# Last norms of an expert layer between the projection steps of the next attention

## What was changed

The barriers after the patch stage and after the first expert layer are taken out. The first is put inside the branches, behind the read of the flag, and the near branch now stands after the far one. The last 32 slots of the first expert layer are called from the first nine projection steps, eight in the first step and three in each later one; each transposing step waits for the norms of its own groups, and the first for the last addition. The first two hidden products are issued one round earlier. The near norm's slots and its two square roots are moved. In three of four batches the second attention takes its tiles in plain order, and turns its four output chunks together; only the last batch keeps the last tile in second place.

```diff
-        STAGES = 4
+        STAGES = 3
...
-            NEAR_AT_STEPS = [0, 1, 3, 4, 5, 6, 7, 10, 11, 13, 14, 15, 16, 17]
+            NEAR_AT_STEPS = [0, 1, 7, 8, 9, 10, 11, 14, 15, 21, 22, 23, 24, 25]
+            NEAR_ROOTS = [5, 19]
...
+                EARLY = -1
...
-                        if norms and s == 0:
+                        if norms and s == EARLY:
                             hidden(0)
                             hidden(1)
...
                def rest():
-                    for s in range(FROM, NSUP + 2 * norms + 1):
+                    for s in range(FROM, NSUP if norms else NSUP + 1):
                         for x in range(E):
...
+                            slot(s, x)
...
-                                if s * E + x - NEAR_AT in (NEAR_AT_STEPS[1] + 1, NEAR_AT_STEPS[8] + 1):
-                                    near_deviation(e, (s * E + x - NEAR_AT) // (NEAR_AT_STEPS[8] + 1))
...
+                        if s * E + x - NEAR_AT in NEAR_ROOTS:
+                            near_deviation(e, NEAR_ROOTS.index(s * E + x - NEAR_AT))
...
         def near_or_far(e, near, far_, norm0=None, norm1=None, norm2=None, after=None):
             beyond = e.value_load(any_far[0:1, 0:1])
-            with e.If(beyond <= 0):
-                near(e)
+            e.drain().then_inc(stage_done, 1)
             with e.If(beyond > 0):
+                e.wait_ge(stage_done, 5 * 2)
                 for k, step in enumerate((norm0, lambda: far_(e), norm1, norm2, after)):
...
+            with e.If(beyond <= 0):
+                e.wait_ge(stage_done, 5 * 2)
+                near(e)
...
-            for j in (0, TPB - 1, *range(1, TPB - 1)):
+            for j in (range(TPB) if i < B - 1 else (0, TPB - 1, *range(1, TPB - 1))):
...
+        NORM_SLOTS = 3
+
+        def norm_slots(slot, n):
+            ready = f0["add_at"] + 2
+            for k in range(ready + (n - 1) * NORM_SLOTS if n else 0, ready + n * NORM_SLOTS):
+                if k < 2 * E0:
+                    slot(len(f0["order"]) + k // E0, k % E0)
...
                 tiles_, k = step_tiles(Y, i, s)
+                first = i * TPB + s * SUP
+                groups = range(first // SUP, (first + k - 1) // SUP + 1)
+                e.wait_ge(S["scaled"], max(2 * f0["order"].index(g) + 2 for g in groups))
+                if n == 0:
+                    e.wait_ge(S["y_added"], len(f0["order"]))
...
-        def a1_vector(e, between):
+        def a1_vector(e, last_norms, between):
             for n, (i, s) in enumerate(STEPS):
+                norm_slots(last_norms, n)
...
-            stage_end(e, 2)
...
-            stage_end(e, 3)
```

More of the change, by code:

```diff
@@ L1281, in between, with slot @@
                         copy_gates(0)
+                def slot(s, x):
+                    n = s * E + x
+                    if live(s) and (norms or n >= 2):
+                        act(n)
+                    if x == GATES_COPY and live(s + 1):
+                        copy_gates(s + 1)
+                    if x == XT_COPY and live(s + LEAD):
+                        copy_xt(s + LEAD)
+                    if x == EXP_AT and live(s + EXP_OF):
+                        exponents(s + EXP_OF)
+                    if norms:
+                        norms_after(s, x)
+                        if s * E + x - NEAR_AT in NEAR_ROOTS:
+                            near_deviation(e, NEAR_ROOTS.index(s * E + x - NEAR_AT))
+                    else:
+                        if x == 6 and ln_live(s + LEAD + 1):
+                            ln_square(e, s + LEAD + 1)
+                        if x == 1 and ln_live(s + LEAD):
+                            ln_deviation(e, s + LEAD)
@@ L1305, in c_scalar @@
-                return between, act, rest
+                            slot(s, x)
+                return between, act, slot, rest
             BEST = 5
@@ L1430, in between, with slot @@
                             gate_step(e, gate_ch, g, step)
+                def slot(s, x):
+                    n = s * E + x
+                    if live(s):
+                        w = pairs(s) * P
+                        if x % QUAD == 0:
+                            q = n // QUAD
+                            e.wait_ge(wb_loaded[q % WB_SLOTS], at[q % WB_SLOTS] + 32 * (q // WB_SLOTS + 1))
+                        e.wait_ge(S["used"], at["used"] + n + 1)
+                        if x == 0:
+                            if s >= 2:
+                                e.wait_ge(S["y_turned"], at["y_turned"] + s - 1)
+                            dst = total[s % 2]
+                        else:
+                            k = s * ADDS + x - 1
+                            if k >= TR:
+                                e.wait_ge(S["summed"], at["summed"] + k - TR + 1)
+                            dst = term[k % TR]
+                        e.scalar_tensor_tensor(out=dst[:, 0:w], in0=out_bank[n % YB][:, 0:w], scalar=bcol(name + "_b2", x),
+                                               in1=wb[n // QUAD % WB_SLOTS][:, x % QUAD, 0:w], op0=ALU.add, op1=ALU.mult
+                                               ).then_inc(S["weighted"], 1)
+                    if x == ADD_AT and live(s - 1):
+                        add_out(s - 1)
+                    if norms:
+                        norms_after(s, x)
+                        if live(s) and s * E + x - NEAR_AT in NEAR_AT_STEPS:
+                            near_norm(e, near_ch, NEAR_AT_STEPS.index(s * E + x - NEAR_AT))
+                    else:
+                        gating_after(s, x)
                 def rest():
@@ L1436, in rest @@
                     e.wait_ge(Z["o_added"], B * SPB)
-                  for s in range(FROM, NSUP + 1 + 2 * norms):
+                  for s in range(FROM, NSUP if norms else NSUP + 1):
                       for x in range(E):
[L1439 to L1466, removed]
+                          slot(s, x)
                   ends["dve"] = at["dve"] + gate_ch.n
-                return between, rest
+                return between, slot, rest
             def set_places(e):
@@ L1491, in c_gpsimd @@
                             ln_centre(e, s + LEAD + 1)
-            return {"ends": ends, "set_places": set_places, "ready_scale": ready_scale, "c_gpsimd": c_gpsimd, "c_scalar": c_scalar, "c_vector": c_vector, "c_tensor": c_tensor,
+            return {"ends": ends, "order": ORDER, "add_at": ADD_AT, "set_places": set_places, "ready_scale": ready_scale, "c_gpsimd": c_gpsimd, "c_scalar": c_scalar, "c_vector": c_vector, "c_tensor": c_tensor,
                     "c_sync": c_sync}
@@ L2294, in build @@
         READY_UNIT = TURN_GROUP[1] + 2
-        LAST_GROUP = [(CHUNK_END[i][SPB - 1] + LAGU) // 2 * 2 for i in range(B)]
-        GATES_UNIT = LAST_GROUP[B - 1] + 6
+        LAST_GROUP = (CHUNK_END[B - 1][SPB - 1] + LAGU) // 2 * 2
+        GATES_UNIT = LAST_GROUP + 6
         AHEAD_PERIOD = 8
@@ L2318, in out_turn, with together @@
         def out_turn(i, s):
-            return i * SPB + (s + 1) % SPB
+            return i * SPB + (s if i < B - 1 else (s + 1) % SPB)
+        def together(i):
+            return range(SPB if i < B - 1 else SPB - 1)
         def score_bank(u):
@@ L2488, in a1_tensor @@
                         if u in BATCH_END:
-                            for c in range(SPB - 1):
+                            for c in together(BATCH_END.index(u)):
                                 turn_out(BATCH_END.index(u), c)
-                        if u + LAGU - 2 in LAST_GROUP:
-                            turn_out(LAST_GROUP.index(u + LAGU - 2), SPB - 1)
+                        if u + LAGU - 2 == LAST_GROUP:
+                            turn_out(B - 1, SPB - 1)
                 if n == NU:
@@ L2497, in a1_tensor, with a1_scalar @@
                 between(n)
-        def a1_scalar(e, between, act):
+        def a1_scalar(e, last_norms, between, act):
             for n, (i, s) in enumerate(STEPS):
+                norm_slots(last_norms, n)
                 k = step_tiles(Y, i, s)[1]
@@ L2544, in a1_scalar @@
                                  scale=-1.0).then_inc(Z["f_ready"], 1)
-                if u - 1 in LAST_GROUP:
-                    copy_out(LAST_GROUP.index(u - 1), SPB - 1)
+                if u - 1 == LAST_GROUP:
+                    copy_out(B - 1, SPB - 1)
                 if u in TURN_GROUP:
-                    for c in range(SPB - 1):
+                    for c in together(TURN_GROUP.index(u)):
                         copy_out(TURN_GROUP.index(u), c)
@@ L2619, in a1_vector @@
                     tile_sums(LASTU.index(u - SUMS_LAG))
-                if u - 4 in LAST_GROUP:
-                    add_out(LAST_GROUP.index(u - 4), SPB - 1)
+                if u - 4 == LAST_GROUP:
+                    add_out(B - 1, SPB - 1)
                 if u - 1 in TURN_GROUP:
-                    for c in range(SPB - 1):
+                    for c in together(TURN_GROUP.index(u - 1)):
                         add_out(TURN_GROUP.index(u - 1), c)
@@ L2686, in _ @@
```

(16 more changed lines are left out.)

## What the kernel has to compute

```python
h = _L0_tok_ref(x, ...)                       # 3x3 patches, gated by a small network
h = jnp.concatenate([h, txt], axis=1)
h = h + _L0_attn_ref(_layernorm(h), ...)      # 8 heads, edges among the first 512 rows, own layernorm
h = h + _L0_ffn_ref(_layernorm(h), ...)       # 16 experts, top 2, layernorm of x + moe
h = h + _L1_attn_ref(_layernorm(h), ...)      # one head, softmax over the query axis
h = h + _L1_ffn_ref(_layernorm(h), ...)       # 8 experts, top 2
```

## Where the time went without the edit

| | us |
|---|---|
| median of 3 runs | 1713.8 (1712.1 to 1716.67) |
| the profiled execution | 1714.7 |
| its span in the profile | 1712.9 |
| TensorE (PE) busy | 1521.7 (89%) |
| VectorE (DVE) busy | 1168.9 (68%) |
| ScalarE (ACT) busy | 1023.6 (60%) |
| GpSimd (POOL) busy | 764.4 (45%) |

### Profiler output for the unedited kernel

How to read it: one execution, slowest core, us unless ns; L and a number is a source line. 1 busy time by engine, 2 the same in 40 slices (tenths; PEclk the granted TensorE clock), 3 DMA queues, 4 the chain that set the end, 5 groups by cost and what they waited for, 6 DMA issues and landing times.

```text
span 1712.9 us, 24803 instructions
## 1 busy us (share of the span) xinstructions
PE 1521.7 (89%) x8288; PEld 665.0 (39%) x8288; DVE 1168.9 (68%) x2538; ACT 1023.6 (60%) x1766; POOL 764.4 (45%) x796
## 2 busy tenths in 40 slices
PE   0999977978858899999999598999998999999998
PEld 0666655545532233333333243333333333333333
DVE  4466668887736677778777545666666657588885
ACT  1444445766724587777777434555555655688874
POOL 3756773656504456655656201112214121256555
PEclk9999989998978899999999798999999999999999
DMA  9544011000007455555555000000000002256665
GB/s 233 111 80 81 2 46 55 1 1 1 1 6 169 94 132 124 128 125 126 135 133 132 1 1 0 1 1 1 1 1 1 1 1 51 50 113 130 138 125 121
DMA packets 92180, 113.65 MB, mean 66 GB/s; under 512 B 42808, under 2 KB 48656, under 8 KB 90768
## 3 DMA queue, kind: packets, MB, share of 16 engines
q1 hardware_dynamic: 84664, 107.14, 29.3%
q10 hardware_dynamic: 3288, 4.80, 0.9%
q0 software_dynamic: 4096, 0.07, 0.2%
HBM read 92.92 MB, written 8.78 MB: 59 GB/s over the span
## 4 chain that ended last, share of the span: by engine, by line
PE 51%; issue 17%; DVE 11%; POOL 8%; ACT 6%; DMA 5%; SPq 1%; POOLq 0%; ACTq 0%; DVEq 0%
PE bank L1037 16%; PE bank L1049 15%; PE bank L2428 5%; DMA edge_cells_dram<-edge_one,edge_cell 5%; POOL edge_cells_dram L530 4%; PE bank L2459 3%; DVE a_nm L2614 2%; DVE a_nmax L1943 2%; POOL a_vs L2361 2%; PE bank L1020 2%; PE bank L1729 1%; PE bank L1718 1%; ACT a_prob L1836 1%; ACT f_hid L1249 1%; PE bank L1013 1%
## 5 line engine op out<-in xcount | busy, mean ns | idle before, releaser
L1486 POOL TENSOR_TENSOR f_total<-f_total,f_term 128x512 f32<-128x512 f32 (+1 forms) x286 | 365.8, 1279 | 328.3 <-DVE f_term L1456 312.8
L1249 ACT ACTIVATE f_hid<-bank,bias 128x1024 f32<-128x1024 f32 (+1 forms) x312 | 326.2, 1075 | 88.1 <-PE bank L1037 86.3
L1037 PE MATMUL bank<-f_XT,f_w 64*128 64x512 f32 (+1 forms) x1248 | 313.5, 613 | 25.8 <-ACT f_hid L1249 25.8
L2614 DVE TENSOR_REDUCE a_nm<-bank 128x1 f32<-128x1024 f32 (+5 forms) x220 | 222.2, 1020 | 155.4 <-PE bank L2428 82.5
L2535 ACT ACTIVATE a_prb<-bank,a_nm 128x1024 f32<-128x1024 f32 (+5 forms) x220 | 209.5, 953 | 194.0 <-DVE a_nm L2614 193.1
L1049 PE MATMUL bank<-f_hid,f_w 128*64 128x512 f32 (+1 forms) x1248 | 295.3, 594 | 1.2 <-DVE H L2604 0.8
L1456 DVE SCALAR_TENSOR_TENSOR f_term<-bank,bias,f_wb 128x512 f32<-128x512 f32 (+1 forms) x286 | 205.5, 724 | 109.3 <-PE bank L1049 95.9
L2428 PE MATMUL bank<-a_QT,a_KT 64*128 64x512 f32 (+4 forms) x848 | 213.0, 575 | 29.3 <-ACT a_prb L2535 27.2
L2361 POOL TENSOR_SCALAR a_vs<-Y,a_fc,a_tot 128x64 f32<-128x64 f32 x192 | 73.2, 398 | 325.2 <-DVE a_tot L2595 315.4
L2459 PE MATMUL bank<-a_prb,a_vs 128*64 128x512 f32 (+4 forms) x848 | 184.3, 540 | 1.3 <-POOL a_vs L2361 1.3
L1037 PEld LDWEIGHTS bank<-f_XT,f_w 64*128 64x128 f32 x1248 | 104.4, 187 | 172.3 <-ACT f_hid L1249 87.8
(11 more groups left out here) (304 smaller groups left out, 2079.3 us busy)
## 6 DMA issues: line engine op xcount, KB each, us to landing
f_wb<-f_gates_dram SPq DMA_DIRECT2D x156, 512.0 KB, 6.8
edge_cells_dram<-blank ACTq DMA_DIRECT2D x4, 1024.0 KB, 10.0
img_row<-img_col SPq DMA_DIRECT2D x4, 841.0 KB, 12.7
img_col<-img_col SPq DMA_DIRECT2D x4, 840.8 KB, 8.8
img_row<-img_col SPq DMA_DIRECT2D x4, 826.5 KB, 16.3
img_col<-in_x_dram SPq DMA_DIRECT2D x4, 784.0 KB, 8.3
edge_cells<-edge_cells_dram SPq DMA_DIRECT2D x3, 1024.0 KB, 8.1
out_dram<-H SPq DMA_DIRECT2D x9, 256.0 KB, 10.2
```

Source lines behind the costliest of these rows:

```text
L1037: mm = e.matmul(hidden_bank[n % 2][:, h, 0:w], w1[h * D:(h + 1) * D, x, :], XT[h * D:(h + 1) * D, s * BANK:s * BANK + w], start=True, stop ...
L1249: e.activation(hid[n % HR][:, :, 0:w], hidden_bank[n % 2][:, :, 0:w], func, bias=bcol(name + "_b1", x)).then_inc(S["act_done"], 1)
L1486: e.tensor_tensor(total[s % 2][:, 0:w], total[s % 2][:, 0:w], term[k % TR][:, 0:w], ALU.add).then_inc(S["summed"], 1)
L2614: e.tensor_reduce(nm[t % RT][:, s:s + 1], src, axes, ALU.max, negate=True).then_inc(Z["max_ready"], 1)
```

## Measured

Run time went down by 0.88%.

The changed kernel takes 1699.41 us (median of 6 runs, 1695.06 to 1701.66) against 1712.03 us for the kernel before in the same comparison (1709.77 to 1716.67): a ratio of 0.9912 with a 95% interval of 0.9894 to 0.9929. It is faster, by some 12 to 18 us. The profiled execution took 1695.99 us with a span of 1694.3, so it is one of the quicker ones; its span is 18.6 us shorter than that of before.

What follows compares the result with a forecast made beforehand. TensorE was taken to bound the kernel nearly everywhere, so its idle time counts. The terms 9 + 4 + 1 + 7 + 1 sum to 22 us gained, giving 1692 us, range 1683 to 1703.

Steps and rivals of the forecast that it cites:

- The tail of lone norms at the layer's end: End of first expert layer: projections can begin about 10.5 us earlier, norms mostly hide between steps; 9 us counted.
- The jump over the far branch on entering the first expert layer: Entering the first expert layer: TensorE loses 4.64 us of issue, and falls through with the near branch last; 4 us.
- The value load ahead of the barrier: Value load placed ahead of the barrier: perhaps 1 us more gained.
- The later roots of the near norm: Roots three slots later let VectorE finish first, ending ScalarE's waits for near moments; 7 of 12.5 us counted.
- The early hidden products: Issuing hidden products early gives little, perhaps 1 us, since the second activation still waits for the gating.
- The order of tiles in three batches: Order of tiles in three batches: put at zero.
- The forecast's way to a slower time: In-order VectorE-ScalarE waits cost about 2 us per projection step, outputs turned together stall attention: 1722 us; slower 0.03.

## Looking back

### Why the prediction was partly right

The main cause of the gain is that TensorE no longer stands idle in two places. Between the last addition of the first expert layer and the first projection it waited 10.56 us for the last norms and a barrier, and now waits 0.15. In the first four groups of that layer it waited for the near norm's roots, and the stretch from the first to the 64th weighted product fell by 10.10 us. With the lone norms and their barrier alone put back the kernel took 1704.58 us, and with the near norm's slots alone put back 1707.58, against 1699.41 for the whole change; the second is clear of the noise, the first is at its edge, with the 10.56 us back in its trace. A third gain stands in the traces and was not found in the total: on entering the layer TensorE lost 4.18 us and now loses 0.29.

The forecast was 1692 us within 1683 to 1703, a gain of 22 us; measured are 12.6 us between the medians. The time lies inside the range, 7.4 us above the likeliest case. Point by point:

1. **The tail of lone norms at the layer's end: counted as 9 us, right in kind and nearly in size.** From the 192nd weighted product to the first score it was 90.27 us before and 80.93 to 82.76 in the six builds with the norms between the steps, a gain of 7.4 to 9.3. The norms hide as forecast. What the projections give back is one stall of 1.21 us behind a key copy, in all six, and clock. In four of the six the granted clock fell once more right behind that stall, and their projections took 55.45 to 55.73 us; in the changed kernel and the one with the order and the early products put back it did not, and they took 53.20 and 53.37, against 52.87 before. Four query products just behind the stall show the two levels, first in the changed kernel, then with the order of tiles put back:

```profile
964.25 1.08 PE L2430 MATMUL bank<-a_XT,a1w 64*64 64x512 f32 x4
```

```profile
963.67 1.97 PE L2430 MATMUL bank<-a_XT,a1w 64*64 64x512 f32 x4
```

The first step begins at the low level in all eight traces: in the changed kernel, after TensorE had been idle for 4.74 us, its four key products ran 2.03 us, and those of the next step 1.13. The Trainium skill, "TensorE: Matmul & The Clock Gate" (What's actually happening), says of the array that "the default state is throttled, and activity releases the throttle". The trace agrees with it in these 2.03 and 1.13 us.

2. **The jump over the far branch on entering the first expert layer: counted as 4 us, right in the trace.** The stretch from the first attention's last addition to the layer's first transpose fell from 4.18 to 0.29 us in every one of six builds with the near branch last, and with the old order of branches put back it was 3.75. The Trainium skill, "Runtime: NRT & Kernel Launch" (Instruction fetch mechanics), states that a taken branch to a target outside the instruction window already fetched forces a fetch before work goes on. The traces agree with it: 4.21 us of issue ahead of the first transpose with the jump, none without; that this issue time is a fetch, no row shows. In total the kernel with the old branches took 1699.91 us, no more than the changed one, so that the gain reaches the end is not shown. Its runs had a higher granted clock (0.967 in the mean against 0.964). Each run's span times its mean granted clock, a rough estimate of the span at full clock, is 1639.8 us in the mean against 1635.9. That would fit a gain hidden by the clock, but runs of one kernel spread there by 2 to 3 us.

3. **The value load ahead of the barrier: counted as 1 us, wrong.** The read of the flag left ScalarE's chain behind the barrier and entered GpSimd's ahead of it, and GpSimd is last to arrive because of its 128 indirect writes of the edges. The chain of waits, first before, then after, shows the same two pieces in the other order (the load of the flag takes 0.49 us, the drain at the barrier 1.53), 2.17 us in all before and 2.09 after:

```profile
247.85 1.53 POOLq L184
...
249.41 0.49 ACTq L2225
...
250.02 0.22 ACT n_factors L615
```

```profile
250.35 0.49 POOLq L2235
...
250.88 1.54 POOLq L2236
...
252.44 0.22 ACT n_factors L615
```

4. **The later roots of the near norm: counted as 7 us, undersized.** The forecast held back 5.5 of 12.5 us of stalls because VectorE's work stays. From the first to the 64th weighted product the time fell by 10.10 us; the first 16 gained 12.95, the next 16 lost 1.72 and the 32 behind them 1.13. Spread over 26 slots instead of 18, most of that work fits beside the expert products. With the slots put back alone the stalls of 4.61 and 7.94 us returned exactly.

5. **The early hidden products: counted as 1 us gained, wrong in sign.** With them put back alone the kernel took 1694.48 us. The lead-in, from the layer's first transpose to its first weighted product, fell from 24.00 to 22.17 us and the first 16 products from 34.6 to 33.8, so they cost 2.7 us where it can be seen. All eight traces agree: the lead-in takes 23.99 to 24.02 us in the five with the early products and 22.17 in the three without. The forecast rightly saw that the second activation waits for the gating, and missed the rest. With these products done early TensorE idles 3.38 us just ahead of the rush, and the granted clock is 0.50 over the lead-in (the 1.2 GHz level), where it was 0.64 before. Four hidden products then took 2.08 us instead of 1.13.

6. **The order of tiles in three batches: put at zero without a reason, not borne out.** With the old order alone put back the kernel took 1692.63 us. The second attention shows some 2.2 us of that at most (446.4 us in the mean of five traces against 444.2 of three, and the two sets overlap). The lead goes with a higher granted clock of the runs, 0.969 in the mean against 0.964; each run's span times that clock, in the mean, is no lower (1637.6 us against 1635.9). So by that rough estimate the old order does not save work, and whether it raises the clock is open. It is open too whether the last two points add: put back one at a time they gain 4.9 and 6.8 us, together 9.0, but beside the kernel before of their own groups the three gain 21.8, 23.7 and 22.9.

So the terms that gain came to about as much in the traces as forecast (9.3, 3.9 and 10.1 us against 9, 4 and 7), the early products took 2.7 us of it back, and the order perhaps some more. Beside them the changed kernel's traced run began its first attention 2.42 us later and took 2.33 us longer over it. In all eight traces that length goes with the start: 243.9 to 245.9 us where it starts by 250.93, and 247.1 to 247.6 where it starts at 252.44 or later. That TensorE bounds the kernel nearly everywhere, from which the forecast started, does not hold there: between 250 and 325 us it is busy for 14.25 to 21.58 of each 25 us. The start hangs on the end of GpSimd's indirect writes, which the change does not touch; why it came late in five of the seven kernels with some part of the change was not tried. The forecast's way to a slower time, a round trip of some 2 us between VectorE and ScalarE in each of nine projection steps, did not come about: TensorE has one stall of 1.21 us there.

### What to carry to other kernels

Before moving work forward into an engine's idle time, ask what the engine will then do at the moment it is needed: here a pair of products done early left a gap just ahead of the critical ones, and these ran at half clock. A chain of small operations that ends a layer can be fed between the steps of the next one at little cost, if each step waits only for the tiles that it reads and the engines concerned are busy half the time. Moving a wait ahead of a barrier saves nothing where the engine that arrives last has the same wait. And before a few microseconds between two kernels are put down to their code, the granted clock of their runs should be compared.

### What was not expected of the hardware

The first attention took 1.3 to 3.6 us longer in the five traces in which it began 1.5 to 3.4 us later than in the other three. The granted clock differs there, in three windows of 25 us (window and length, then busy us of PE, PEld, DVE, ACT and POOL, then granted clock, DMA share and GB/s); first the kernel with early products and order put back, which starts at 250.56, then the changed one, which starts at 252.44:

```profile
250.00:275.00 25.00, 15.06 (x92) 12.39 (x93) 20.53 (x22) 18.81 (x46) 17.65 (x6) 0.77 0.48 169
275.00:300.00 25.00, 17.81 (x135) 14.64 (x135) 22.09 (x33) 12.49 (x25) 4.31 (x5) 0.98 0.00 1
300.00:325.00 25.00, 23.25 (x134) 14.86 (x136) 22.06 (x34) 19.96 (x34) 25.00 (x12) 0.87 0.00 1
```

```profile
250.00:275.00 25.00, 14.25 (x82) 11.23 (x83) 15.63 (x20) 18.17 (x45) 17.19 (x6) 0.70 0.48 169
275.00:300.00 25.00, 19.91 (x140) 17.45 (x138) 22.33 (x30) 13.12 (x27) 2.92 (x4) 0.90 0.00 1
300.00:325.00 25.00, 21.58 (x116) 13.16 (x118) 19.76 (x23) 16.88 (x29) 23.12 (x11) 0.80 0.00 1
```

Which of the two, the later start or the lower clock, comes first is not shown.

GpSimd's 128 indirect writes of the edges, whose code is the same in all of them, also end at other times from trace to trace: the first norm, which waits for them, starts between 250.02 and 253.45 us in eight traces. In the kernel before the last write was issued at 245.61 us and landed 2.13 us later, in the changed one at 247.19 and 3.05 us later. There is one trace of each kernel, so builds and runs cannot be told apart here. Differences of 2 or 3 us between two kernels can be read from stages of their traces, and hardly from their medians.
